# Turning the attention probabilities in two row tiles of the TensorE array instead of the full array

**Profile.** How to read it: one execution, slowest core, us unless ns; L and a number is a source line. 1 busy time by engine, 2 the same in 40 slices (tenths; PEclk the granted TensorE clock), 3 DMA queues, 4 the chain that set the end, 5 groups by cost and what they waited for, 6 DMA issues and landing times.

```text
span 1746.6 us, 50872 instructions
## 1 busy us (share of the span) xinstructions
PE 1575.0 (90%) x17892; PEld 1110.9 (64%) x18020; DVE 1375.7 (79%) x3503; ACT 1383.1 (79%) x4309; POOL 1292.7 (74%) x1717
## 2 busy tenths in 40 slices
PE   4687999999999999999999999999999999998874
PEld 2364666767666676766766676676667666666643
DVE  4667778788888878888888888888897888877462
ACT  3366688897989888798888879798888879888773
POOL 2465778788777878878787887778788777778562
PEclk8798999999999999999999999999999999999997
DMA  4010111011011101101110101111110111111101
GB/s 129 7 29 7 35 23 35 11 29 40 21 35 35 35 17 31 39 22 33 35 35 17 44 26 26 29 35 35 31 37 19 26 29 35 29 35 29 29 23 31
DMA packets 58135, 54.51 MB, mean 31 GB/s; under 512 B 7538, under 2 KB 42780, under 8 KB 57756
## 3 DMA queue, kind: packets, MB, share of 16 engines
q1 hardware_dynamic: 57884, 51.25, 11.6%
HBM read 13.48 MB, written 8.39 MB: 13 GB/s over the span
## 4 chain that ended last, share of the span: by engine, by line
PE 38%; ACT 27%; POOL 14%; issue 10%; DVE 10%; DMA 0%; POOLq 0%; SPq 0%; ACTq 0%; DVEq 0%
ACT probs L928 8%; PE bank L690 5%; POOL qk_rows L1341 5%; POOL qk_rows L1338 5%; PE bank L717 4%; PE bank L641 4%; DVE room L1106 3%; PE bank L785 3%; PE bank L745 3%; PE bank L702 3%; PE bank L657 3%; PE bank L756 3%; PE bank L729 3%; ACT probs_t L819 3%; ACT h_cols L819 2%
## 5 line engine op out<-in xcount | busy, mean ns | idle before, releaser
L928 ACT ACTIVATE probs<-bank,s_low 128x128 f32<-128x128 f32 x1024 | 361.2, 395 | 20.3 <-DVE s_low L1154 19.7
L1338 POOL TENSOR_TENSOR qk_rows<-qk_rows,qk_tmp 128x512 f32<-128x512 f32 x256 | 332.8, 1300 | 8.6 <-DVE qk_tmp L1142 8.5
L1351 POOL TENSOR_TENSOR probs<-probs,s_rden 128x512 f32<-128x512 f32 x256 | 265.1, 1057 | 61.8 <-DVE s_rden L1163 61.8
L690 PE MATMUL bank<-wqkv_sb,h_cols 128*128 128x512 f16 x1152 | 277.6, 386 | 20.7 <-DVE h_cols L1117 14.9
L1341 POOL TENSOR_TENSOR qk_rows<-qk_rows,qk_rnorm 128x512 f32<-128x512 f32 x256 | 271.3, 1060 | 20.1
L928 ACT ACTIVATION_READ_ACCUMULATOR probs<-bank,s_low 128x1 f32 x1024 | 240.8, 235 | 0.0
L690 PEld LDWEIGHTS bank<-wqkv_sb,h_cols 128*128 128x128 f16 x1152 | 105.7, 99 | 167.6 <-issue 38.3
L819 ACT ACTIVATE probs_t<-bank 128x512 f32<-128x512 f32 x256 | 143.8, 620 | 63.9 <-PE bank L729 62.7
L1139 DVE TENSOR_TENSOR qk_rows<-bank,rope 128x512 f32<-128x512 f32 x256 | 174.9, 683 | 13.2 <-POOL qk_rows L1341 13.1
L1125 DVE TENSOR_REDUCE qk_sum<-qk_sq 128x16 f32<-128x1024 f32 x128 | 154.1, 1204 | 34.0 <-ACT qk_sq L887 33.7
L1106 DVE TENSOR_TENSOR room<-bank,const 128x512 f32<-128x512 f32 x256 | 158.6, 680 | 26.2 <-PE bank L641 26.2
(11 more groups left out here) (154 smaller groups left out, 3654.9 us busy)
## 6 DMA issues: line engine op xcount, KB each, us to landing
v_even<-v_rows SPq DMA_DIRECT2D x224, 128.0 KB, 2.3
x_in<-in_L_attn_x SPq DMA_DIRECT2D x16, 256.0 KB, 3.1
kept_rows<-x_in SPq DMA_DIRECT2D x16, 256.0 KB, 2.7
x_back<-kept_rows SPq DMA_DIRECT2D x16, 256.0 KB, 2.9
out<-x_back SPq DMA_DIRECT2D x16, 256.0 KB, 2.8
qk_rows<-in_constants SPq DMA_DIRECT2D x1, 1024.0 KB
hidden<-in_L_ffn_wqkv SPq DMA_DIRECT2D x1, 768.0 KB
qk_rows<-in_L_ffn_wqkv SPq DMA_DIRECT2D x1, 768.0 KB
```

The costliest lines, as they stand in the source:

```text
L690: mm = pe.matmul(to[:, :], h_cols[st.l][:, x_half, st.j * P:(st.j + 1) * P], wqkv_sb[:, st.l, w_half, w * INNER:(w + 1) * INNER], start=(n ...
L928: act.activation(probs[st.l][:, n, :], bank[b[half]][:, c * P:(c + 1) * P], ACT.Exp, bias=s_low[st.l][:, a, n:n + 1], accum_out=s_sum[st.l ...
L1338: pool.tensor_tensor(rows(w), rows(w), qk_tmp[l][:, w, :], ALU.add).then_inc(pool_qk.of(st), 1)
L1351: pool.tensor_tensor(probs[l][:, mine, :], probs[l][:, mine, :], s_rden[l][:, a, mine].unsqueeze(2).to_broadcast([P, PAIRS, P]), ALU.mult) ...
```

**Timings so far.**

- Time, median of 3: 1745.91 us
- The profiled execution's own span: 1746.6 us
- PE (TensorE matmul) busy: 1575.0 us, 90%, 17892 instructions
- PEld (weight load) busy: 1110.9 us, 64%
- DVE (VectorE) busy: 1375.7 us, 79%
- ACT (ScalarE) busy: 1383.1 us, 79%
- POOL (GpSimd) busy: 1292.7 us, 74%
- Granted TensorE clock, 400 to 1600 us: 1.00
- Chain that ended last, by engine: PE 38%, ACT 27%, POOL 14%, issue 10%, DVE 10%

**Reference program.**

```python
DEPTH, HEADS, WINDOW = 2, 8, 64
def local_attention(q, k, v):
    bq = q.reshape(b, h, w, WINDOW, d) * QK_SCALE
    bk, bv = (look_around(bk), look_around(bv))      # windows of 128 keys
    sim = jnp.einsum('bhwid,bhwjd->bhwij', bq, bk)
    sim = jnp.where(mask, -jnp.finfo(sim.dtype).max, sim)
    attn = jax.nn.softmax(sim, axis=-1)
    out = jnp.einsum('bhwij,bhwjd->bhwid', attn, bv)
    return out.reshape(b, h, n, d)
```

**Change tried.** The turn is made of 16 transposes, not 8. Each takes 64 query rows by 128 keys of one head and gives 128 x 64. The lower and the upper 64 rows go to two PSUM banks, so that both banks hold all heads, each for one window. Both banks are complete only with the last head. ScalarE's two copies have the size they had, and each writes every second block of 64 columns of `probs_t`.

```diff
                 def turn_probs(st, banks):
 
-                    for half in range(2):
-                        to = take(banks, half)
-                        pe.wait_ge(*pool_p.at(st, 1 + half))
-                        for c in range(PAIRS):
-                            mm = pe.transpose(to[:, c * P:(c + 1) * P], probs[st.l][:, half * PAIRS + c, :], ident)
-                        mm.then_inc(pe_pt.of(st), 1)
+                    to = [take(banks, w) for w in range(2)]
+                    for n in range(HEADS):
+                        if n % PAIRS == 0:
+                            pe.wait_ge(*pool_p.at(st, 1 + n // PAIRS))
+                        for w in range(2):
+                            rows = slice(w * WIN, (w + 1) * WIN)
+                            mm = pe.transpose(to[w][:, n * WIN:(n + 1) * WIN], probs[st.l][rows, n, :], ident[rows, rows])
+                            if n == HEADS - 1:
+                                mm.then_inc(pe_pt.of(st), 1)
 
                 def probs_turned(st, b):
                     act.wait_ge(*pe_o.at(st, back=1))
-                    for half in range(2):
-                        act.wait_ge(*pe_pt.at(st, 1 + half))
-                        copy(probs_t[st.l][:, half * PAIRS:(half + 1) * PAIRS, :],
-                             pair_of(bank[b[half]][:, :])).then_inc(act_pt.of(st), 1)
+                    for w in range(2):
+                        act.wait_ge(*pe_pt.at(st, 1 + w))
+                        copy(probs_t[st.l][:, :, w * WIN:(w + 1) * WIN],
+                             heads64(bank[b[w]][:, :])).then_inc(act_pt.of(st), 1)
```

**Outcome.** Run time went up by 0.81%.

The changed kernel takes 1759.2 us, median of 4 runs (1758.12 to 1761.97), and the kernel before 1746.24 us, median of 4 (1745.42 to 1747.93). The ratio is 1.0081, 95% interval 1.0066 to 1.0097. The forecast was 1728 us.

What follows compares the result with a forecast made beforehand. TensorE, busiest at 90% of the span, was taken as the bound. 128 turns, each 0.22 us shorter, give 28 us; ScalarE takes a third, leaving about 18 us off 1746.24 us: 1728 us, range 1713 to 1754 us.

Steps and rivals of the forecast that it cites:

- The turn: Transposes of the probabilities on TensorE: from 0.87 to 0.65 us, 0.22 us less, times 128 turns 28 us.
- a pair of row tiles: In the turn on TensorE: two 64-column transposes run side by side in 55 ns, eight pairs a turn.
- The weight loads of the row tiles: On TensorE in the turn: loads stay 128 columns wide, 141 ns each, and were expected to keep up.
- time that a turn of the probabilities occupies on TensorE should mostly come off the end: On TensorE, the busiest engine at 90%: most of the 28 us saved in the turns shortens the kernel.
- a third of it (28 us become 18) allowed for ScalarE: At ScalarE's copies after the turn: their delay takes a third of the gain, 28 us become about 18 us.
- the first of ScalarE's two copies about 0.2 us later: Behind the turn: no overlap with its second half; 0.2 us later, up to 0.6 us where GpSimd's division limits.
- The switch of the array: At each turn on TensorE: entering and leaving the tiled array costs 0.21 us, taken from the mixing.
- The rival named in the forecast: In the turn: wide loads take turns, 109 ns a pair, turn 1.08 us, 27 us more, 1773 us; slower 0.17.

**Why the prediction was wrong.**

**What held.** The turn (the transposes of one tile's probabilities, 128 in all) was forecast to fall from 0.87 to 0.65 us, and it is 0.64 us in the chain of the changed kernel. That the sum came out so close is in part luck, as both its terms were off: a pair of row tiles was put at 55 ns and takes 63, so eight take 0.50 us and not 0.44, and what comes on top of them was put at 0.21 us and is 0.14. The weight loads of the row tiles keep up (139 ns each, 76.0 us of busy time for 2048 of them, against 114.9 us for 1024 before). From a turn's first matmul to the next group's first, the turns are 25.5 us shorter over the whole trace, where 28 us had been forecast; part of that is a wait for the second bank that moved from the middle of the turn to ahead of it (between 250 and 1250 us the turns get 5.6 us shorter by that move alone, without any tiling).

**The step that failed: "time that a turn of the probabilities occupies on TensorE should mostly come off the end", with a third of it (28 us become 18) allowed for ScalarE.** None of it came off, and the kernel is 13 us slower. The main cause is the hand-over of the two PSUM banks. In the new layout each bank holds all heads, so a turn needs both before it starts, and both are complete only at its end. The kernel before with that hand-over alone (both banks waited for ahead of the first transpose, both signalled with the last two) and nothing tiled is 24.7 us slower (1774.11 against 1749.41 us). With the same hand-over, tiling the transposes is a gain, but of about half of that loss: the change is 0.8% over the kernel before and the untiled hand-over 1.5%.

**The copies.** The forecast put the first of ScalarE's two copies about 0.2 us later and took that as a delay of ScalarE, paid out of a third of the gain. The delay is smaller, its price larger. The forecast should have asked what TensorE's next groups wait for. Before, the first copy ran beside the second half of the turn. Counted from the turn's first matmul, medians between 250 and 1250 us, the first copy started at 0.75 us and the two ended at 1.35 and 1.84 us before; now it starts at 0.80 us (0.05 us later, not 0.2) and they end at 1.40 and 1.89 us. A copy takes what it took (0.60 us, medians), so its writing every second block is no cost. The turn is 0.23 us shorter, the copies come 0.05 us later, and the groups that need a freed bank or the copied probabilities wait the saving out: TensorE's waits for these copies grew from 9.3 to 33.5 us. With only the completion signals of the kernel before moved to the end of the turn it took 16.6 us more. With the change made only in the 38 turns that nothing delays at their start, the kernel was no faster (1750.45 against 1749.41 us): between 250 and 1250 us, 2.3 us saved in the turns and 3.4 us more in the groups behind them. With the copies cut to half of their columns in both kernels, so that half of the heads are left out, the changed one stood 1.0 us behind and not 13 (1724.22 and 1723.22 us).

The Trainium skill, "TensorEngine Tiling (Array Packing)", section "PSUM Bottleneck", says that tiling speeds up TensorE but not the emptying of PSUM, and that after a fourfold speedup the copy out of it may become what limits. These runs agree, already at a turn 1.4 times as fast (0.87 against 0.64 us): ScalarE's copies took 143.8 us before and 140.7 us after, and halving their columns took 26.1 us off the kernel before.

**The second bank.** The wait for the second bank was not in the forecast at all. Before, a turn began in the bank that was free and reached the second 0.44 us later. Now it can't begin until the second is free. Full-array groups ahead of a turn became 19.4 us longer over the whole trace, three quarters of what the turns became shorter. By itself this wait is dear only in part: with both banks taken ahead, and nothing else changed, the kernel took 4.8 us more, because a wait in the middle of the turn goes away.

**The switch of the array.** It was priced at 0.21 us for entering and leaving, from the mixing. That is not what an entry shows. After an f16 matmul of 512 columns the next group starts 215 ns later if it is full-array too, and 309 ns later if it is tiled: 94 ns for the change of shape. In the mixing this lies ahead of its first matmul, in the group before, and so outside the 0.21 us. The forecast thus left 94 ns out of the turns that follow a full-array group, at most 90 x 94 ns, 8.5 us. The switch shows in full at 26 of the 59 such places between 250 and 1250 us (91 to 95 ns longer each, 2.4 us in all). At the other 33 the group ahead is 191 to 465 ns longer, and the wait for the second bank covers the switch in whole or in part. All 59 together are 14.0 us longer; with the hand-over and no tiling they are 10.5 us longer, so between 2.4 and 3.5 us of the 14.0 are the switch (an estimate). It adds to the loss, but the changed kernel pays it and still loses less (13.0 us) than the untiled one with the same hand-over (24.7 us).

The Trainium skill, "TensorEngine Tiling (Array Packing)", section "Key Properties", says that a change of tiling mode drains TensorE. The trace agrees: at each change of shape that nothing else delays, the first matmul starts about 70 ns before the last of the old shape ends, and 163 ns before where the shape stays (the profile models these ends).

**The rival named in the forecast.** Its strongest case against itself was that the wide weight loads of the two row tiles take turns, 109 ns a pair and 1773 us. It did not come about: a pair takes 63 ns.

**What stays open.** Granted clock between 1250 and 1700 us is 0.97 in the profiled changed kernel and 0.99 before. The stretches at 1.2 GHz between 250 and 1660 us, seven after the change and none before, go with at most some 4 us of the profiled run's 9.7 (an estimate, from how far the matched groups fall behind across them). What makes the clock fall more often was not isolated. The untiled kernel with the same hand-over has no such stretch between 250 and 1700 us and is slower still, so the main cause does not rest on the clock. A layout was not run that keeps the pairs of row tiles and lets the first copy start at half time.

**What to carry to other kernels.**

When a step between two engines gets shorter, look at when its consumer can start, not at the step: here 0.23 us less on TensorE moved the copies by +0.05 us, and the next groups waited for the copies. A layout in which every output buffer is complete only at the end gives up the overlap of the two halves, and taking all buffers at the start gives up the time in which the last one was still being emptied. Here the first cost 16.6 us alone and the second 4.8 us, of 1749 us. Check both, by the list of waits behind and ahead of the step, before counting what the engine saves.

**What the runs showed of the hardware that was not expected.**

- Row-tiled transposes of 64 x 128 float32 weights and 64 columns take 63 ns for a pair, after a first pair of 83 to 112 ns. In 80 of the 128 turns the two of a pair start 3 to 5 ns apart and the next pair about 59 ns later; in 41 turns all start evenly, every 30 to 33 ns; the time of the turn is the same (490 ns from first to last start). The column-tiled mixing, with the same 64 columns, starts the two of a pair 7 ns apart and the next pair 52 ns later in 105 of its 128 groups, 59 ns for a pair.
- A change of array shape costs 94 ns on entry after a 512-column f16 matmul (309 ns against 215 ns), and about the same after float32 transposes of 128 columns (203 ns against 109 ns).
- ScalarE's copy time was worth half its size in the kernel's time: 256 copies shortened from 0.62 to 0.40 us each (143.8 to 96.0 us busy) took 26.1 us off a kernel whose busiest engine was TensorE at 90%, 0.55 of the 47.8 us of copying saved.
